# A decoder layer on one core: cross steps reordered, value groups paired, router operations joined, first norm moved to ScalarE

## The chip, the cores and the metric

One core of a Trainium2 chip runs the whole kernel. The metric is device microseconds of one execution, the median over runs. TensorE (PE) multiplies, VectorE (DVE), ScalarE (ACT) and GpSimd (POOL) do the elementwise work, SyncE (SP) issues most DMAs. Each engine runs its own list of instructions in order and waits on semaphores.

## The reference

Input `x` and a context are 64 batches of 128 tokens by 256. One layer, each step with a residual and a layer norm without weights behind it:

```
x = layernorm(x + attn(x))          # 16 heads of 16, rope, causal
x = layernorm(x + xattn(x, ctx))    # two one-head attentions and a gate
x = layernorm(x + ffn(x))           # 16 experts, 512 tokens each

xattn: c = softmax(Qc Ks^T / 16) Vs ; s = softmax(Qs Kc^T / 16) Vc
       gate = sigmoid([c, s] Wg^T + bg) ; gate * c + (1 - gate) * s
ffn:   xn = x / sqrt(mean(x^2) + eps) * norm_weight
       logits = xn Wr^T + br ; probs = softmax(logits)
       each expert takes its 512 tokens of highest logit, runs fc1, gelu, fc2;
       outputs are weighted with probs and divided by the sum of their weights
```

## The kernel before, in words

The program has three stages. `decoder_attention` does both attentions, their norms and the router for all batches; `choose_tokens` finds each expert's 512 tokens; the expert stage gathers, multiplies and scatters. The diff lies in `decoder_attention` alone.

That stage works on groups of G = 2 batches, 32 groups. A pass `i` of its loop overlaps five groups: self-attention of group i, the projections of i + 1 and i + 2, the first norm and cross features of i - 1, the cross attention and gate of i - 2, the router of i - 3. A pass has eight steps, s = 0 to 7 (batch j = s // 4, unit t = s % 4 of four heads). Every engine has its own `body(i)` in which the order of its work is written out by hand, step by step; semaphores connect them. Nothing reorders it.

TensorE's step begins with `transpose_probs` of this step, `scores` of two steps ahead and `weigh_values` of the step before (four products of 128x32, one per head, into four column strips of the array), then what else the step has. Products whose operands are split into a high and a low part go through `split_product`, so line 564 stands for many of them. Bank 2 holds the transposed probabilities, banks 3 and 4 the attention outputs, bank 5 takes turns for projections, transposes of roped q and k, of `x1` and of `xn`, and the router; banks 6 and 7 belong to the cross attention.

Steps that the prediction names:
- `cross_scores` (L779) needs `values_out` (VectorE, L1243), which adds a bias to what `cross_values` made. In VectorE's step 0 stand `qk_out` (L1135, which empties bank 5 of the q/k projection), `values_out(0, 0)`, the copy of the probabilities (L1168), `maxima` (L1159), `cross_maxima` (L1250), `norm1_stats` (L1197 to L1203, up to the variance), `values_out(1, 0)`.
- GpSimd's pass starts with `norm1_root` (L500, L502), which waits for that variance; rope follows (L458 to L471), then the split of x, the context, gate ends, the root and rope of the second batch.
- `transpose_qk` (L606) needs rope; `cross_weigh` (L798) needs ScalarE's copy `cross_probs_out` (L1016).
- The first norm `norm1` (L1213) is a `tensor_scalar` on VectorE; it makes `x1`, which `transpose_x1` (L692) transposes in step 5. ScalarE's `x1T_out` (L972, L975) takes the result to `x1T_raw`, VectorE's `x1T_low` (L1219) makes its low part. Behind that on VectorE come the gate, the second norm's statistics, GpSimd's roots for it (L513 to L523), `norm2`, `rms_norm` (L1314) and the next pass's `qk_out`.
- The router works per batch: `router_maximum` (L1323, L1325), exponentials on ScalarE (L1061), `router_probs` (L1332 to L1335).

Of the kernel before, what the change touches and what calls it, by code (L numbers as in the profile page):

```python
# [66 lines left out]
def decoder_attention(nc, d, qk_dram, x2_dram, rows_dram, logits_dram, probs):  # L67


    with ExitStack() as ctx:  # L70
# [19 lines left out]

        bqkv = sb("bqkv", [P, 3 * D])
# [33 lines left out]
        probs_T = sb("probs_T", [P, 2, HU, T])  # L125
# [7 lines left out]
        rstd1 = sb("rstd1", [P, 2, 1])  # L133
        x1 = sb("x1", [P, G, D])
# [10 lines left out]
        mixed = sb("mixed", [P, 2, 2, D])  # L145
# [67 lines left out]
        rstd1_ready = sem("rstd1_ready")  # L213
# [118 lines left out]
        def _(sp):  # L332
# [40 lines left out]
            def body(i):  # L373
                if isinstance(i, int) and i < -1:
                    return
                back = i - 1 if isinstance(i, int) else sp.snap(i - 1)
                if exists(i - 3):
                    for j in range(G):
                        n = G * (i - 3) + j
                        need(sp, x2_ready, n + 1)  # L380
                        sp.dma_start(x2_dram[:, bass.ts(n, 1), :], x2[:, j:j + 1, :]).then_inc(x2_stored[j], 16)
                load_x(sp, i + 2, 0)
                load_x(sp, i + 2, 1)
                if exists(i - 1):
                    need(sp, xscores_done, G * (i - 1))
                    sp.dma_start(cT_raw[:], d["cT"][:, :, bass.ts(back, GT)]).then_inc(cT_loaded, 16)
                spread(i + 1, 0)
                if exists(i - 3):
                    need(sp, lgT_ready, i - 2)
                    sp.dma_start(logits_dram[:, bass.ts(i - 3, GT)], lgT[:]).then_inc(lgT_stored, 16)  # L390
                    for j in range(G):
                        n = G * (i - 3) + j
                        need(sp, row_ready, n + 1)
                        sp.dma_start(rows_dram[:, bass.ts(n, 1), :], row[:, j:j + 1, :]).then_inc(row_stored[j], 16)
                if exists(i):

                    need(sp, pre1_ready, G * i)
                    sp.dma_start(xb[:], d["x"][:, bass.ts(i, G), :]).then_inc(x_loaded, 16)
                spread(i + 1, 1)
# [7 lines left out]
        def _(pool):  # L407
# [85 lines left out]
            def norm1_root(g, j):  # L493

                if not exists(g):
                    return
                n = G * g + j
                need(pool, x1_ready, n - 1)
                need(pool, var1_ready, n + 1)
                pool.tensor_tensor(rstd1[:, j], mv1[:, j, 1:2], eps_col[:], ALU.add).then_inc(pool1, 1)  # L500
                need(pool, pool1, n + 1)
                pool.tensor_tensor(rstd1[:, j], rstd1[:, j], minus_half[:], ALU.pow).then_inc(rstd1_ready, 1)  # L502
# [52 lines left out]
        def _(pe):  # L555
# [36 lines left out]
            def transpose_qk(g, j):  # L592
# [3 lines left out]
                if j == 0:  # L596

                    need(pe, v_ready, G * g)
                    need(pe, lg_step, G * (g - 3))
# [40 lines left out]
            def weigh_values(g, j, t):  # L640
# [3 lines left out]
                if t == 0:  # L644
                    need(pe, v_ready, n + 1)

                    need(pe, pre1_ready, n - 1)
                need(pe, (probsT_even, probsT_odd)[t % 2], UNITS // 2 * n + t // 2 + 1)
                last = None
                for h in range(HU):  # L650
                    last = pe.matmul(bank[3 + j][2 * HD * h:2 * HD * (h + 1), t * T:(t + 1) * T], v_aug[:, j, HU * t + h, :],  # L651
                                     probs_T[:, t % 2, h], start=True, stop=True)
# [192 lines left out]
            def router_T(g):  # L845
# [3 lines left out]
                need(pe, lg_step, G * (g + 1))  # L849
# [9 lines left out]
            def body(i):  # L859
# [3 lines left out]
                for s in range(G * UNITS):  # L863
                    transpose_probs(*unit(i, s))
                    scores(*unit(i, s + 2))
                    weigh_values(*unit(i, s - 1))
                    if s == 0:
                        cross_scores(i - 2, 0)
                        cross_values(i - 2, 1, 0)
                        for j in range(G):  # L870
                            transpose_xn(i - 3, j)
                    if s == 1:
# [5 lines left out]
                    if s == 2:  # L878
                        transpose_cross(i - 2, 0)
                        transpose_heads(i - 1, 1)  # L880
                        cross_weigh(i - 2, 0)
                        transpose_qk(i + 1, 0)
# [31 lines left out]
        def _(act):  # L914
# [18 lines left out]
            def probs_out(g, j, t):  # L933
# [3 lines left out]
                need(act, av_done, u - 1)  # L937
                need(act, probsT_done, u + 1)
                act.activation(probs_T[:, 1].rearrange("p h t -> p (h t)"), bank[2][:], ACT.Copy).then_inc(probsT_odd, 1)
# [10 lines left out]
            def out_evacuate(g, j):  # L950
# [4 lines left out]
                need(act, av_done, UNITS * (n + 1))  # L955
                act.activation(outT[:, j].rearrange("p u t -> p (u t)"), bank[3 + j][:], ACT.Copy).then_inc(outT_ready, 1)

            def heads_out(g, j):
# [5 lines left out]
                act.activation(headsT[:, j, 0].rearrange("p c t -> p (c t)"), bank[3 + j][:, 0:D], ACT.Copy).then_inc(headsT_high, 1)  # L964

# [89 lines left out]
            def router_exponentials(g, j):  # L1055
# [3 lines left out]
                need(act, row_ready, n - 1)  # L1059
                need(act, lmax_ready, n + 1)  # L1060
# [11 lines left out]
            def body(i):  # L1072
                for s in range(G * UNITS):
# [3 lines left out]
                    if s == 2:  # L1077
                        cross_probs_out(i - 2, 0)
                    if s == 3:
# [26 lines left out]
                    if s == 4:  # L1106
                        out_evacuate(i, 0)
                        mixed_out(i - 2, 1)
                    if s == 5:
# [12 lines left out]
        def _(dve):  # L1122
# [14 lines left out]
            def v_out(g, j):  # L1137
# [3 lines left out]
                need(dve, av_done, UNITS * (n - 1))  # L1141
# [20 lines left out]
            def probs_out(g, j, t):  # L1162
# [3 lines left out]
                need(dve, av_done, u - 1)  # L1166
                need(dve, probsT_done, u + 1)
                dve.tensor_copy(probs_T[:, 0].rearrange("p h t -> p (h t)"), bank[2][:]).then_inc(probsT_even, 1)  # L1168
# [21 lines left out]
            def norm1_stats(g, j):  # L1190
# [9 lines left out]
                need(dve, rstd1_ready, n - 1)  # L1200
# [4 lines left out]
            def norm1(g, j):  # L1205
# [3 lines left out]

                need(dve, kept, g)  # L1210
                need(dve, x1T_done, g)
                need(dve, rstd1_ready, n + 1)
                dve.tensor_scalar(x1[:, j], pre1[:, j], mv1[:, j, 0:1], rstd1[:, j], ALU.subtract, ALU.mult).then_inc(x1_ready, 1)  # L1213
# [102 lines left out]
            def router_maximum(g, j):  # L1316
                if not exists(g):
                    return
                n = G * g + j
                need(dve, lexp_ready, n - 1)  # L1320
                need(dve, lgT_done, g)
                need(dve, lg_done, G * (g + 1))
                dve.tensor_tensor(lg[:, j], bank[5][:, D + j * E:D + (j + 1) * E], br[:], ALU.add).then_inc(lg_step, 1)  # L1323
                need(dve, lg_step, n + 1)
                dve.tensor_reduce(out=lmax[:, j], in_=lg[:, j], axis=AX_X, op=ALU.max, negate=True).then_inc(lmax_ready, 1)  # L1325

            def router_probs(g, j):
                if not exists(g):
                    return
                n = G * g + j  # L1330
                need(dve, lexp_ready, n + 1)
                dve.reciprocal(lrec[:, j], lsum[:, j]).then_inc(lrec_ready, 1)  # L1332
                need(dve, lrec_ready, n + 1)
                dve.tensor_scalar(row[:, j, D:ROW], lexp[:, j], lrec[:, j], None, ALU.mult)
                dve.tensor_scalar(probs[:, bass.ts(n, 1), :].rearrange("p o e -> p (o e)"), lexp[:, j], lrec[:, j], None, ALU.mult).then_inc(row_ready, 1)  # L1335

            def body(i):
                for s in range(G * UNITS):
# [3 lines left out]
                    if s == 2:  # L1342
                        v_out(i, 1)
                        for j in range(G):
                            router_maximum(i - 3, j)
# [10 lines left out]
                    if s == 0:  # L1356
                        cross_maxima(i - 2, 0)
                        norm1_stats(i - 1, 0)
                        values_out(i - 2, 1, 0)
                    if s == 1:  # L1360
                        normalise_heads(i - 1, 1)
                        cross_maxima(i - 2, 1)
                        norm1(i - 1, 0)
# [6 lines left out]
                    if s == 4:  # L1370
                        for j in range(G):
                            router_probs(i - 3, j)
                        v_out(i + 1, 0)
                        norm1(i - 1, 1)
# [832 lines left out]
```

## Time and profile before

| | |
|---|---|
| runs | 1898.46, 1894.02, 1895.81 us; median 1895.81 |
| profiled execution | 1899.69 us, span 1897.8 us |
| TensorE busy | 1572.4 us, 83% of the span |
| VectorE, ScalarE, GpSimd busy | 1459.4, 950.4, 1065.6 us |
| attention stage | to about 1240 us |
| token choice, experts | about 1240 to 1320, from 1320 |

Busy time is the union of an engine's instructions. In a row of the time line the two numbers ahead are start and duration in us of a merged run of like instructions, `x` their count, and the bracket is the idle time of the engine just before, with what ended it. A float32 product leaves two records, so a group of four value products is x8.

### The profile page before, as it was taken

To read this page: it belongs to the slowest core of one execution; us is meant where nothing else is said; L and a number is where in the kernel's file an instruction comes from. 1 tells how busy PE (TensorE), PEld (TensorE's weight loads), DVE (VectorE), ACT (ScalarE), POOL (GpSimd) and SP (SyncE) were. 2 spreads that over 40 slices of the span, in tenths; PEclk is the share of its full clock that TensorE was granted. 3 is DMA by queue.
4 is the path that set the end of the run, shared out by engine and by line. 5 is a ranking of instruction groups with operands and counts; after the bars stand their busy time and mean duration, and the time that the engine had idled before them with its cause. 6 is when DMAs were issued, how large, how long until landed. Compare 5 with 4: busy or idle time off the path is not lost. (4 is left out here: it accounts for less than half of the span.)

```text
span 1897.8 us, 41605 instructions
## 1 busy us (share of the span) xinstructions
PE 1572.4 (83%) x12341; PEld 1375.2 (72%) x12466; DVE 1459.4 (77%) x3491; ACT 950.4 (50%) x2607; POOL 1065.6 (56%) x1467
## 2 busy tenths in 40 slices
PE   5899999999999999999999999711349999999950
PEld 4788888888888888888888888610238887888850
DVE  4588888888888888888888878668938787777735
ACT  2556656665665665666566566300224444333416
POOL 4555555655555565565555563300047888888733
PEclk8899999999999999999999999955669999999985
DMA  5433333343333333243333332010034554445428
GB/s 178 119 86 118 110 108 103 112 112 91 119 107 108 103 112 117 89 126 107 98 115 111 108 98 80 30 36 0 1 98 133 138 123 126 131 112 137 106 36 341
DMA packets 152993, 203.22 MB, mean 107 GB/s; under 512 B 27936, under 2 KB 130208, under 8 KB 147184
## 3 DMA queue, kind: packets, MB, share of 16 engines
q1 hardware_dynamic: 136880, 176.88, 29.6%
q0 software_dynamic: 14336, 17.35, 5.3%
q10 hardware_dynamic: 1728, 8.39, 1.1%
q8 instruction: 24, 0.39, 0.1%
q14 instruction: 25, 0.20, 0.0%
HBM read 134.28 MB, written 68.26 MB: 107 GB/s over the span
## 5 line engine op out<-in xcount | busy, mean ns | idle before, releaser
L929 ACT ACTIVATE probs_a<-bank,nmax 128x128 f32<-128x128 f32 x1024 | 297.1, 400 | 11.8 <-DVE nmax L1159 10.8
L1910 PE MATMUL cbank<-xeT,w 128*128 128x512 f32 x768 | 197.4, 416 | 31.1 <-ACT h_full L1964 25.8
L1964 ACT ACTIVATE h_full<-cbank,b 128x512 f32<-128x512 f32 x128 | 88.1, 688 | 237.4 <-PE cbank L1910 181.0
L1910 PEld LDWEIGHTS cbank<-xeT,w 128*128 128x128 f32 x768 | 151.4, 200 | 72.3 <-ACT h_full L1964 31.4
L1159 DVE TENSOR_REDUCE nmax<-bank 128x4 f32<-128x512 f32 x256 | 174.3, 681 | 13.3 <-PE bank L622 12.9
L1927 PE MATMUL cbank<-w,h 128*128 128x256 f32 x1536 | 183.8, 280 | 0.6 <-DVE h L2008 0.6
L1927 PEld LDWEIGHTS cbank<-w,h 128*128 128x128 f32 x1536 | 180.7, 188 | 1.8 <-DVE h L2008 1.0
L637 PE MATMUL bank<-ident,probs_a 128*128 128x128 f32 x1024 | 154.7, 274 | 0.3 <-DVE probs_T L1168 0.2
L622 PE MATMUL bank<-kstack,qstack 128*128 128x256 f32 x512 | 150.9, 376 | 1.4 <-ACT probs_a L929 1.4
L637 PEld LDWEIGHTS bank<-ident,probs_a 128*128 128x128 f32 x1024 | 122.3, 142 | 10.1 <-issue 0.6
L1862 POOL DMA_INDIRECT x_rows<-y,scatter_rows x64 | 107.6, 1681 | 18.0 <-issue 18.0
L564 PE MATMUL bank<-wqk,xT 128*128 128x512 f32 x384 | 106.3, 413 | 12.4 <-DVE wv L1127 10.2
L2006 DVE CAST h<-h_full 128x512 fp32r<-128x512 f32 x128 | 84.8, 663 | 37.6 <-ACT h_full L1964 37.1
L651 PE MATMUL bank<-probs_T,v_aug 128*32 128x128 f32 x2048 | 109.5, 286 | 0.0
L513 POOL TENSOR_TENSOR rrms<-mv,eps_col 128x2 f32<-128x2 f32 x32 | 6.2, 194 | 180.7 <-DVE mv L1297 180.7
L622 PEld LDWEIGHTS bank<-kstack,qstack 128*128 128x128 f32 x512 | 98.4, 192 | 9.7
L564 PE MATMUL bank<-wg,mixedT 128*128 128x256 f32 x768 | 103.4, 283 | 2.3 <-DVE mixedT L1271 2.3
L500 POOL TENSOR_TENSOR rstd<-mv,eps_col 128x1 f32<-128x1 f32 x64 | 12.2, 190 | 163.7 <-DVE mv L1203 163.7
L274 POOL TENSOR_TENSOR pool_pad<-eps_col 1x1 f32<-1x1 f32 x128 | 30.4, 238 | 127.3 <-DMA cT_raw<-in_cT 126.6
L564 PEld LDWEIGHTS bank<-wg,mixedT 128*128 128x128 f32 x768 | 95.8, 188 | 4.5 <-DVE mixedT L1271 4.3
L458 POOL TENSOR_TENSOR by_cos<-qkb,rope_cos 128x512 f32<-128x512 f32 x64 | 82.1, 1283 | 26.7 <-DVE qkb L1135 26.7
L2008 DVE TENSOR_TENSOR h<-h_full,h 128x512 fp32r<-128x512 f32 x128 | 89.0, 695 | 4.4
(267 smaller groups left out, 4484.4 us busy)
## 6 DMA issues: line engine op xcount, KB each, us to landing
qk_halves<-qkT SPq DMA_DIRECT2D x64, 512.0 KB, 2.7
w_raw<-in_w SPq DMA_DIRECT2D x32, 1024.0 KB, 4.9
qstack<-qk_halves SPq DMA_DIRECT2D x192, 128.0 KB, 2.9
kstack<-qk_halves SPq DMA_DIRECT2D x384, 64.0 KB, 2.8
normed_rows<-row SPq DMA_DIRECT2D x64, 136.0 KB, 1.8
xT_raw<-in_xT SPq DMA_DIRECT2D x64, 128.0 KB, 2.4
xb<-in_x SPq DMA_DIRECT2D x32, 256.0 KB, 2.7
cT_raw<-in_cT SPq DMA_DIRECT2D x32, 256.0 KB, 3.0
```

What stands on the lines that cost most here:

```text
L564: last = pe.matmul(out, stationary(a, c), moving(b, c), start=(k == 0 and c == 0), stop=(k == len(PASSES) - 1 and c == chunks - 1))
L622: last = pe.matmul(bank[t % 2][:, k * 2 * T:(k + 1) * 2 * T], qstack[:, j, tile, :], kstack[:, j, :, tile, :], start=False, stop=(k == 1))
L637: last = pe.transpose(bank[2][:, h * T:(h + 1) * T], probs_a[:, t, h], ident[:])
L651: last = pe.matmul(bank[3 + j][2 * HD * h:2 * HD * (h + 1), t * T:(t + 1) * T], v_aug[:, j, HU * t + h, :], probs_T[:, t % 2, h], start=Tr ...
L929: last = act.activation(probs_a[:, t, h], bank[t % 2][:, h * T:(h + 1) * T], ACT.Exp, bias=nmax[:, UNITS * j + t, h:h + 1])
L1159: dve.tensor_reduce(out=nmax[:, UNITS * j + t], in_=bank[t % 2][:].rearrange("p (h k) -> p h k", h=HU), axis=AX_X, op=ALU.max, negate=True ...
L1862: pool.indirect_dma_start(sum_all, bass.IndirectOffsetOnAxis(ap=scatter_rows[:, k, q:q + 1], axis=0), y[:, k, q], None, compute_op=ALU.add ...
L1910: last = pe.matmul(bank[m % 2][:], w1[:, k, a, c, m * P:(m + 1) * P], xeT[:, b, c, :], start=(s == 0 and c == 0), stop=(s == 2 and c == DC ...
L1927: last = pe.matmul(bank[5 + q % 2][:, 0:D], h[:, k, a, m, q * P:(q + 1) * P], w2[:, k, b, m, :], start=(s == 0 and m == 0), stop=(s == 2 a ...
L1964: act.activation(h_full[:, m % 2], bank[m % 2][:], ACT.Gelu, bias=b1[:, k, m:m + 1]).then_inc(gelu_ready, 1)
L2006: dve.tensor_copy(h[:, k, 0, m], h_full[:, m % 2]).then_inc(h_high, 1)
L2008: dve.tensor_tensor(h[:, k, 1, m], h_full[:, m % 2], h[:, k, 0, m].bitcast(F32), ALU.subtract).then_inc(h_ready, 1)
```

## The change

- TensorE, step 0: `cross_scores(0)` goes behind `cross_values(1, 0)` and the `xn` transposes. Step 2: `transpose_qk(0)` goes ahead of `cross_weigh(0)`. VectorE, step 0: `values_out(1, 0)`, `norm1_stats`, `cross_maxima` in this order.
- `weigh_values` takes two units at a time, in the even steps, so a group has eight products; `probs_T` has a slot for each of four units instead of two. `av_done` counts pairs.
- `router_maximum` and `router_probs` handle both batches in one operation each; the multiplications by a per-partition scalar become `tensor_tensor` with a broadcast operand. SP's row stores and ScalarE's exponentials wait for both batches.
- `norm1` goes to ScalarE as `x1 = pre1 * rstd1 + shift1`, in step 2 and step 4; VectorE makes `shift1 = -mean * rstd1` (128x1) in its place, as `shift`.
- `mixed` moves into the buffer `shared`.

The diff without declarations and unchanged context:

```diff
+mixed_at = 4 * GT + G * 2 * VW
+mixed = shared[:, mixed_at:mixed_at + G * 2 * D].rearrange("p (j s n) -> p j s n", j=G, s=2)
...
-probs_T = sb("probs_T", [P, 2, HU, T])
+probs_T = sb("probs_T", [P, UNITS, HU, T])
...
-                need(sp, row_ready, n + 1)
+                need(sp, row_ready, i - 2)
...
-        pool.tensor_tensor(rstd1[:, j], rstd1[:, j], minus_half[:], ALU.pow).then_inc(rstd1_ready, 1)
+        pool.tensor_tensor(rstd1[:, j], rstd1[:, j], minus_half[:], ALU.pow).then_inc(rstd1_made, 1)
...
-            need(pe, lg_step, G * (g - 3))
+            need(pe, lg_step, g - 3)
...
-    def weigh_values(g, j, t):
-        if not exists(g):
-            return
-        n = G * g + j
-        if t == 0:
+    def weigh_values(g, j, half):
+        if not exists(g):
+            return
+        n = G * g + j
+        if half == 0:
-        need(pe, (probsT_even, probsT_odd)[t % 2], UNITS // 2 * n + t // 2 + 1)
-        last = None
-        for h in range(HU):
-            last = pe.matmul(bank[3 + j][2 * HD * h:2 * HD * (h + 1), t * T:(t + 1) * T], v_aug[:, j, HU * t + h, :],
-                             probs_T[:, t % 2, h], start=True, stop=True)
+        need(pe, probsT_even, UNITS // 2 * n + half + 1)
+        need(pe, probsT_odd, UNITS // 2 * n + half + 1)
+        last = None
+        for t in (2 * half, 2 * half + 1):
+            for h in range(HU):
+                last = pe.matmul(bank[3 + j][2 * HD * h:2 * HD * (h + 1), t * T:(t + 1) * T], v_aug[:, j, HU * t + h, :],
+                                 probs_T[:, t, h], start=True, stop=True)
...
-        need(pe, lg_step, G * (g + 1))
+        need(pe, lg_step, g + 1)
...
-            weigh_values(*unit(i, s - 1))
+            if s % 2 == 0:
+                g, j, t = unit(i, s - 1)
+                weigh_values(g, j, t // 2)
-                cross_scores(i - 2, 0)
+                cross_scores(i - 2, 0)
...
+                transpose_qk(i + 1, 0)
-                transpose_qk(i + 1, 0)
...
-        need(act, av_done, u - 1)
+        need(act, av_done, 2 * (G * g + j) + t // 2 - 1)
-        act.activation(probs_T[:, 1].rearrange("p h t -> p (h t)"), bank[2][:], ACT.Copy).then_inc(probsT_odd, 1)
+        act.activation(probs_T[:, t].rearrange("p h t -> p (h t)"), bank[2][:], ACT.Copy).then_inc(probsT_odd, 1)
...
-        need(act, av_done, UNITS * (n + 1))
+        need(act, av_done, 2 * (n + 1))
...
+    def norm1(g, j):
+        if not exists(g):
+            return
+        n = G * g + j
+        need(act, kept, g)
+        need(act, x1T_done, g)
+        need(act, shift1_ready, n + 1)
+        act.activation(x1[:, j], pre1[:, j], ACT.Identity, scale=rstd1[:, j], bias=shift1[:, j]).then_inc(x1_ready, 1)
...
-        need(act, row_ready, n - 1)
-        need(act, lmax_ready, n + 1)
+        need(act, row_ready, g)
+        need(act, lmax_ready, g + 1)
...
+                norm1(i - 1, 0)
...
+                norm1(i - 1, 1)
...
-        need(dve, av_done, UNITS * (n - 1))
+        need(dve, av_done, 2 * (n - 1))
...
-        need(dve, av_done, u - 1)
+        need(dve, av_done, 2 * (G * g + j) + t // 2 - 1)
-        dve.tensor_copy(probs_T[:, 0].rearrange("p h t -> p (h t)"), bank[2][:]).then_inc(probsT_even, 1)
+        dve.tensor_copy(probs_T[:, t].rearrange("p h t -> p (h t)"), bank[2][:]).then_inc(probsT_even, 1)
...
-        need(dve, rstd1_ready, n - 1)
+        need(dve, shift1_ready, n - 1)
-    def norm1(g, j):
-        if not exists(g):
-            return
-        n = G * g + j
-        need(dve, kept, g)
-        need(dve, x1T_done, g)
-        need(dve, rstd1_ready, n + 1)
-        dve.tensor_scalar(x1[:, j], pre1[:, j], mv1[:, j, 0:1], rstd1[:, j], ALU.subtract, ALU.mult).then_inc(x1_ready, 1)
+    def shift(g, j):
+        if not exists(g):
+            return
+        n = G * g + j
+        need(dve, x1_ready, n - 1)
+        need(dve, rstd1_made, n + 1)
+        dve.scalar_tensor_tensor(shift1[:, j], mv1[:, j, 0:1], -1.0, rstd1[:, j], ALU.mult, ALU.mult).then_inc(shift1_ready, 1)
...
-    def router_maximum(g, j):
-        if not exists(g):
-            return
-        n = G * g + j
-        need(dve, lexp_ready, n - 1)
+    def router_maximum(g):
+        if not exists(g):
+            return
+        both = [P, G, E]
+        need(dve, lexp_ready, G * g)
-        dve.tensor_tensor(lg[:, j], bank[5][:, D + j * E:D + (j + 1) * E], br[:], ALU.add).then_inc(lg_step, 1)
-        need(dve, lg_step, n + 1)
-        dve.tensor_reduce(out=lmax[:, j], in_=lg[:, j], axis=AX_X, op=ALU.max, negate=True).then_inc(lmax_ready, 1)
-    def router_probs(g, j):
-        if not exists(g):
-            return
-        n = G * g + j
-        need(dve, lexp_ready, n + 1)
-        dve.reciprocal(lrec[:, j], lsum[:, j]).then_inc(lrec_ready, 1)
-        need(dve, lrec_ready, n + 1)
-        dve.tensor_scalar(row[:, j, D:ROW], lexp[:, j], lrec[:, j], None, ALU.mult)
-        dve.tensor_scalar(probs[:, bass.ts(n, 1), :].rearrange("p o e -> p (o e)"), lexp[:, j], lrec[:, j], None, ALU.mult).then_inc(row_ready, 1)
+        dve.tensor_tensor(lg[:], bank[5][:, D:D + G * E].rearrange("p (j e) -> p j e", j=G), br[:].unsqueeze(1).to_broadcast(both),
+                          ALU.add).then_inc(lg_step, 1)
+        need(dve, lg_step, g + 1)
+        dve.tensor_reduce(out=lmax[:], in_=lg[:], axis=AX_X, op=ALU.max, negate=True).then_inc(lmax_ready, 1)
+    def router_probs(g):
+        if not exists(g):
+            return
+        both = [P, G, E]
+        need(dve, lexp_ready, G * (g + 1))
+        dve.reciprocal(lrec[:], lsum[:]).then_inc(lrec_ready, 1)
+        need(dve, lrec_ready, g + 1)
+        dve.tensor_tensor(row[:, :, D:ROW], lexp[:], lrec[:].to_broadcast(both), ALU.mult)
+        dve.tensor_tensor(probs[:, bass.ts(g, G), :], lexp[:], lrec[:].to_broadcast(both), ALU.mult).then_inc(row_ready, 1)
...
-                for j in range(G):
-                    router_maximum(i - 3, j)
+                router_maximum(i - 3)
...
+                values_out(i - 2, 1, 0)
+                norm1_stats(i - 1, 0)
-                norm1_stats(i - 1, 0)
-                values_out(i - 2, 1, 0)
-                norm1(i - 1, 0)
+                shift(i - 1, 0)
...
-                for j in range(G):
-                    router_probs(i - 3, j)
+                router_probs(i - 3)
-                norm1(i - 1, 1)
+                shift(i - 1, 1)
```

## Rows read from the trace of the kernel before

**Rows 1.** Stages: busy us (and instructions) of each engine, clock, DMA share, GB/s.

```profile
200.00:1100.00 900.00, 857.45 (x7316) 751.46 (x7413) 751.97 (x1844) 559.07 (x1794) 525.17 (x857) 1.00 0.35 108
```

**Rows 2.** TensorE's waits, 200 to 1100 us: total us, times, longest.

```profile
PE bank L779 <- DVE shared L1243: 34.7, 25, 1.5
...
PE bank L798 <- ACT xprobs_T L1016: 7.9, 25, 0.3
```

**Rows 3.** Time line of TensorE at three cross scores: start, duration, names, count, idle before.

```profile
133.17 0.68 PE L779 MATMUL bank<-cT_raw,shared 128*128 128x128 f32 x4 [1.44 <-DVE shared L1243]
...
648.32 0.49 PE L779 MATMUL bank<-cT_raw,shared 128*128 128x128 f32 x2 [1.49 <-DVE shared L1243]
...
1158.72 0.46 PE L779 MATMUL bank<-cT_raw,shared 128*128 128x128 f32 x2 [1.96 <-DVE shared L1243]
```

**Rows 4.** Time line of TensorE around one value group.

```profile
600.55 0.28 PE L622 MATMUL bank<-kstack,qstack 128*128 128x256 f32 x1
...
600.76 0.43 PE L651 MATMUL bank<-probs_T,v_aug 128*32 128x128 f32 x8
...
600.89 0.29 PE L651 MATMUL bank<-probs_T,v_aug 128*32 128x128 f32 x4
...
601.11 0.33 PE L670 MATMUL bank<-ident,heads 128*128 128x128 f32 x1
```

**Rows 5.** Time line of TensorE, one pass from `x1` transposes to `x1` transposes.

```profile
596.06 0.60 PE L692 MATMUL bank<-ident,x 128*128 128x128 f32 x4
...
609.50 0.43 PE L651 MATMUL bank<-probs_T,v_aug 128*32 128x128 f32 x8
...
611.34 0.71 PE L779 MATMUL bank<-cT_raw,shared 128*128 128x128 f32 x4 [1.41 <-DVE shared L1243]
...
612.26 0.98 PE L564 MATMUL bank<-wxv,x1T 128*128 128x258 f32 x6
...
613.08 0.60 PE L832 MATMUL bank<-ident,row 128*128 128x128 f32 x4
...
620.15 1.13 PE L798 MATMUL bank<-shared,xprobs_T 128*128 128x256 f32 x4 [0.32 <-ACT xprobs_T L1016]
...
621.12 0.60 PE L606 MATMUL bank<-ident,roped 128*128 128x128 f32 x4
...
632.68 0.60 PE L692 MATMUL bank<-ident,x 128*128 128x128 f32 x4
```

**Rows 6.** Time line of VectorE, steps 0 and 1 of that pass.

```profile
610.28 0.68 DVE L1135 TENSOR_TENSOR qkb<-bank,bqkv 128x512 f32<-128x512 f32 x1
...
610.88 0.41 DVE L1243 TENSOR_TENSOR shared<-bank,bxv 128x258 f32<-128x258 f32 x1
...
612.54 0.42 DVE L1250 TENSOR_REDUCE xnmax<-bank 128x2 f32<-128x256 f32 x1
...
613.45 0.41 DVE L1197 TENSOR_TENSOR pre<-bank,xb 128x256 f32<-128x256 f32 x1
...
614.46 0.18 DVE L1203 BATCH_NORM_AGGREGATE mv<-stats 128x2 f32<-128x6 f32 x1
```

**Rows 7.** Time line of GpSimd, the last operation of the first batch's rope.

```profile
618.79 0.73 POOL L471 TENSOR_TENSOR roped<-by_sin,by_cos 128x256 f32<-128x256 f32 x1
```

**Rows 8.** Time line of ScalarE around `x1T_raw` in two passes.

```profile
596.79 0.61 ACT L972 ACTIVATE x1T_raw<-bank 128x512 f32<-128x512 f32 x1
...
634.20 0.40 ACT L1046 ACTIVATE gate_z<-gate_z 128x256 f32<-128x256 f32 x1
...
634.50 0.57 ACT L972 ACTIVATE x1T_raw<-bank 128x512 f32<-128x512 f32 x1
```

**Rows 9.** Groups of VectorE, 200 to 1100 us: count, busy us, mean ns, idle before.

```profile
L1213 DVE TENSOR_SCALAR x<-pre,mv,rstd 128x256 f32<-128x256 f32 x49 | 45.0, 919 | 0.0
...
L1335 DVE TENSOR_SCALAR probs<-lexp,lrec 128x16 f32 x48 | 29.2, 608 | 0.0
...
L1256 DVE TENSOR_SCALAR xbias<-xnmax,shared 128x1 f32<-128x1 f32 x100 | 22.7, 268 | 5.4
```

More of the change, by code:

```diff
@@ L133, in decoder_attention @@
         rstd1 = sb("rstd1", [P, 2, 1])
+        shift1 = sb("shift1", [P, 2, 1])
         x1 = sb("x1", [P, G, D])
@@ L144, in decoder_attention @@
         xprobs_T = sb("xprobs_T", [P, 2, 2, T])
-        mixed = sb("mixed", [P, 2, 2, D])
         mixedT = sb("mixedT", [P, 2, 2, 2 * DC, T], F32R)
@@ L212, in decoder_attention @@
         pool1 = sem("pool1")
-        rstd1_ready = sem("rstd1_ready")
+        rstd1_made = sem("rstd1_made")
+        shift1_ready = sem("shift1_ready")
         x1_ready = sem("x1_ready")
```

## The prediction

> **What bounds the kernel now.** I read the stages first, then TensorE's waits, then one pass of its time line, then the other engines along the chain that ends its wait. In the attention stage TensorE is busy 857 of 900 us at a granted clock of 1.00, the upper level of 2.4 GHz [rows 1]; the reader is to see that no other engine there comes above 752. The diff touches this stage alone; token choice and expert stage are taken as unchanged. The list of waits has just two entries [rows 2]: the cross scores wait for VectorE's `values_out` (34.7 us in 25 passes, 1.39 each), and the weighing of the cross values waits for ScalarE's copy `xprobs_T` (7.9 us, 0.32 each). Both come once a pass: 1.71 us.
>
> The first regular cross-score wait ends at 133.17, the last at 1158.72, with 28 passes between [rows 3]: 36.63 us a pass. Without the two waits TensorE alone would need 36.63 - 1.71 = 34.92.
>
> **Part 1, paired value groups.** A group of four value products costs TensorE more than it streams. From the last score matmul (600.55) to the next foreign one (601.11) pass 0.56 us [rows 4]; between full-array matmuls the step is 0.82/6 = 0.14 (six products from 612.26 to 613.08 [rows 5]). So a group costs 0.42, of which the step from its first four records to its second four is only 0.13 (600.76 to 600.89 [rows 4]). The rest is getting into and out of the narrow shape. A pair is two such groups in a row: 0.42 + 2 x 0.13 = 0.68 in place of 0.84, 0.16 saved, and with four pairs a pass 0.64. No row shows two groups back to back. The bounds are 0 (the second group pays its entry again) and 0.29 a pair (it adds one step only); I take 0.16, since the steps inside one group are the nearest row. The four `probs_T` slots only loosen the waits of the two copies. TensorE's own pass becomes 34.92 - 0.64 = 34.28: the floor.
>
> **Part 2, the order at step 0.** Now the group at 609.50 is followed by the wait until 611.34 [rows 5]. With the new order the group takes its 0.35 (600.76 to 601.11 [rows 4]), the pair adds 0.26, the cross values take 0.82: 610.93. Then come the `xn` transposes, which need bank 5 emptied by `qk_out`: 610.28 + 0.68 = 610.96 [rows 6]. So TensorE goes on at about 611.0, and the scores behind them find `values_out` done (610.88 + 0.41 [rows 6]). The wait of 1.39 shrinks to some 0.1 here. Likewise `cross_weigh` gets the four q/k transposes ahead of it, which cover its 0.32.
>
> **Part 3, what is late next.** The q/k transposes are moved ahead of `cross_weigh`, so they come earlier by its 0.97 us (620.15 to 621.12 [rows 5]), and they need GpSimd's rope. GpSimd runs rope behind the root of the first norm, so it starts when VectorE's variance lands (614.46 + 0.18 = 614.64 [rows 6]) and ends at 618.79 + 0.73 = 619.52 [rows 7], 4.88 later. The edit on VectorE takes `cross_maxima` out from ahead of that variance (0.91, 612.54 to 613.45) and puts a `values_out` in (0.41, as at 610.88 [rows 6]): the variance lands at 614.14, rope ends at 619.02, the transposes start at about 619.07 (0.05 is the signal's way, as from 611.29 to 611.34 above). That is later than TensorE would like, so a ring sets the pass, not the floor:
> - from the `x1` transposes (596.06 [rows 5]) over ScalarE's `x1T_raw` (596.79 [rows 8]), VectorE and GpSimd to the q/k transposes: 619.07 - 596.06 = 23.01;
> - from there to the next `x1` transposes, now 632.68 - 621.12 = 11.56 [rows 5]; plus 0.97 for `cross_weigh`, now behind; minus two value groups that go (0.84), plus 0.26 for the one that becomes a pair: 11.95.
>
> Together 34.96, 0.68 above the floor.
>
> **Part 4, the first norm on ScalarE.** VectorE loses two `tensor_scalar` of 0.919 [rows 9] and gets two 128x1 products (`shift`). No row has a 128x1 operation with two SBUF tensors; the nearest are `xbias`, 128x1, at 0.268, and the removed operation in the same place, 0.919 [rows 9]. I take 0.6, the middle. ScalarE gets two 128x256 operations; from the `tanh` at 634.20 to the next start at 634.50 such a one takes 0.30 [rows 8]. The second stands in ScalarE's queue ahead of logits, `mixedT`, four exponentials, a probability copy, `tanh` and `x1T_raw`, all of which wait while it waits for `shift`, and `x1T_raw` is on the ring. The pass of 632.68 shows the price of a late `x1T_raw`: it starts 1.82 after the transposes, against 0.73 in the pass of 596.06 [rows 5, 8], yet the cross scores start 648.32 - 632.68 = 15.64 after them against 15.28 [rows 3, 5]. So 1.09 us late cost 0.36; I put the rest down to VectorE operations that then miss GpSimd's. New on this way are 0.30 (`norm1`) and 0.27 to 0.92 (`shift`) behind the copy `v_out`, but the router's products ahead of `v_out` shrink. I take half of the 0.36: ring 35.14. The first `norm1` stands ahead of exponentials that TensorE needs next; rope holds TensorE just there, and covers it. Without that cover it costs its 0.30.
>
> The Trainium skill (SBUF — State Buffer, "SBUF: two separate sides") says that VectorE and GpSimd share a port pair as an exclusive lock, and that a VectorE operation with two SBUF inputs waits out a GpSimd operation that reads SBUF. By it both `shift` operations would cost like the removed ones, and the pass would be 35.3; with `xbias` as the measure it would be 35.0. The removed one's 0.919 [rows 9] speaks for the rule, but has another shape.
>
> **Part 5, router in one.** Ten small VectorE operations become five. `probs` costs 0.608 for 128x16 [rows 9]; one for both batches saves about that much VectorE time, at step 4, where VectorE feeds `v_out` and `shift`. Bounds: 0 (the product with a broadcast operand is held up twice as long) and 1.2 a pass (both copies' worth); on the ring it is counted only in the half above. TensorE's router transposes, SP's row stores and the logits now follow both batches, later by less than the 0.6, and nothing of this stage waits for those.
>
> **The sum.** (36.63 - 35.14) x 28 = 42 us. About six passes at the two ends have value groups but other waits: 6 x 0.64 = 4. Together 46. The profiled execution took 1899.7 us (span 1897.8), 3.9 above the median of 1895.8: 1899.7 - 46 = 1853.7, and by the median 1850.
>
> **Rivals.**
> - *The floor.* The variance or rope land some 0.7 sooner than I put them, because VectorE's operations on the ring miss GpSimd's more often, and only TensorE's own 34.28 is left: 2.35 x 28 + 4 = 70, 1826. For: TensorE was 95% busy. Against: rope's 4.88 are serial.
> - *Pairs save nothing.* Each half drains. In the ring a group of 0.42 in place of 0.26: 35.30, and nothing at the ends: 37 us, 1859. Against: 0.13 between the fours.
> - *ScalarE as the new wait.* The first `norm1` ahead of the exponentials and the second ahead of the `x1` transposes cost 0.3 each: 35.74, 25 + 4 us, 1867. For: both stand in the queue before work that TensorE waits for. Against: ScalarE was busy 559 of 900 us [rows 1].
> - *The ring grows past the old pass (slower).* The second `shift`, behind the router products and `v_out`, meets GpSimd's rope products, and ScalarE's whole queue stands behind it. I let each us of `x1T_raw` beyond the late pass above (34.96 + 0.36 = 35.32 at 1.82) cost a full one. At 1.82 + 1.31 = 3.13 us after the transposes the gain is gone; at 4.0 the pass is 37.50: 0.87 x 28 = 24 us slower, 1920. For: one `shift` and two products held up by 0.65 each (0.919 - 0.268) with `norm1` bring 0.73 to 2.98. Against: all three would have to be caught in nearly every pass.
>
> **Chances.** Forecast 0.54, floor 0.18, pairs 0.06, ScalarE 0.14, slower 0.08; 0.02 of the last and 0.01 of the ScalarE case end within no change. The forecast's own range is a pass of 34.9 to 35.5, 1844 to 1860; with the floor and the ScalarE case, 1820 to 1878. This kernel's time is told from no change beyond 0.2% (3.8 us): faster 0.91, the same 0.03, slower 0.06.
>
> **What would show it.** Right: the 1.4 and 0.3 us waits gone; a wait of 0.3 to 0.9 us before the q/k transposes with GpSimd's rope as releaser; value groups of 16 records, 0.8 us from last score to next; a pass near 35.1. Wrong: the pass at 34.3 with no such wait (the ring was shorter), or a wait on ScalarE ahead of the `x1` transposes or of the transposes of the probabilities (part 4 too cheap), or pairs that take 0.84.

## The result

The changed kernel took 1872.51 us (median of 4, 1869.21 to 1875.68) against 1896.37 before: ratio 0.9884, interval 0.9859 to 0.9909. That is some 22 us less; the forecast was 46 less, with 1844 to 1860 as its own range. The sign and the place were right, the size was half.

The stage after the change, as [rows 1] (columns as there), and TensorE's waits from 200 to 1100 us, as [rows 2]:

```profile
200.00:1100.00 900.00, 860.44 (x7566) 767.45 (x7567) 721.99 (x1756) 598.85 (x1879) 537.76 (x875) 1.00 0.37 111
```

```profile
PE bank L838 <- DVE qkb L1155: 18.2, 26, 0.7
...
PE bank L610 <- POOL roped L475: 10.0, 25, 0.4
...
PE bank L568 <- DVE gate_z L1297: 7.1, 22, 0.4
...
PE bank L814 <- ACT shared L1047: 4.1, 25, 0.2
```

The two old waits are gone. Four others stand in their place: the `xn` transposes wait for `qk_out` (18.2 us), the q/k transposes for rope (10.0), the features for `gate_out` (7.1), the transposes of `mixed` for ScalarE (4.1): 39.4 in 25 passes, 1.58 each, against 1.71 before. VectorE is 30 us less busy, ScalarE 40 more.

The pass, as [rows 3]: two `xn` transposes 24 passes apart, (1062.24 - 200.71)/24 = 35.90 us; forecast 35.14, before 36.63.

```profile
200.71 0.33 PE L838 MATMUL bank<-ident,row 128*128 128x128 f32 x1 [0.71 <-DVE qkb L1155]
...
1062.24 0.33 PE L838 MATMUL bank<-ident,row 128*128 128x128 f32 x1 [0.71 <-DVE qkb L1155]
```

The value group, as [rows 4], time line of TensorE:

```profile
600.87 0.28 PE L626 MATMUL bank<-kstack,qstack 128*128 128x256 f32 x1
...
601.07 0.65 PE L657 MATMUL bank<-probs_T,v_aug 128*32 128x128 f32 x16
...
601.65 0.33 PE L795 MATMUL bank<-ident,xprobs 128*128 128x128 f32 x1
```

And a step without a group:

```profile
597.04 0.28 PE L626 MATMUL bank<-kstack,qstack 128*128 128x256 f32 x1
...
597.16 0.60 PE L667 MATMUL bank<-ident,outT 128*128 128x128 f32 x4
```

From the last score to the next foreign matmul a pair takes 0.78; a step without a group goes on after 0.12. A single group took 0.56 [rows 4]. So a pair saves 2 x 0.56 - 0.78 - 0.12 = 0.22, not 0.16, and TensorE's own pass falls by 0.9, not 0.64.

Now one turn of what the pass hangs on, first VectorE, then GpSimd, ScalarE, SP and TensorE (time lines, as [rows 5 to 8]; the last fence is VectorE in the kernel before):

```profile
597.51 0.18 DVE L1223 BATCH_NORM_AGGREGATE mv<-stats 128x2 f32<-128x6 f32 x1
...
611.94 0.42 DVE L1163 TENSOR_TENSOR v_aug<-bank,bqkv 128x256 f32<-128x256 f32 x1 [0.22 <-PE bank L568]
...
612.43 1.17 DVE L1231 SCALAR_TENSOR_TENSOR shift<-mv,rstd 128x1 f32<-128x1 f32 x1
...
618.02 0.72 DVE L1237 TENSOR_TENSOR x1T<-x1T_raw,x1T 128x512 fp32r<-128x512 f32 x1 [1.49 <-ACT x1T L993]
...
618.67 0.95 DVE L1306 SCALAR_TENSOR_TENSOR diff<-gate_z,diff 128x256 f32<-128x256 f32 x1
...
619.65 0.85 DVE L1309 SCALAR_TENSOR_TENSOR pre<-diff,base 128x256 f32<-128x256 f32 x1
...
633.48 0.18 DVE L1223 BATCH_NORM_AGGREGATE mv<-stats 128x2 f32<-128x6 f32 x1
```

```profile
601.85 0.72 POOL L475 TENSOR_TENSOR roped<-by_sin,by_cos 128x256 f32<-128x256 f32 x1
...
603.13 0.73 POOL L441 TENSOR_TENSOR xT<-xT_raw,xT 128x256 fp32r<-128x256 f32 x1
...
608.05 0.18 POOL L278 TENSOR_TENSOR pool_pad<-eps_col 1x1 f32<-1x1 f32 x1 [4.20 <-DMA cT_raw<-in_cT]
...
611.76 0.56 POOL L506 TENSOR_TENSOR rstd<-rstd,minus_half 128x1 f32<-128x1 f32 x1
...
612.29 1.29 POOL L462 TENSOR_TENSOR by_cos<-qkb,rope_cos 128x512 f32<-128x512 f32 x1
```

```profile
613.71 0.60 ACT L982 ACTIVATE x<-pre,shift,rstd 128x256 f32<-128x256 f32 x1 [1.86 <-DVE shift L1231]
...
616.44 0.40 ACT L1064 ACTIVATE gate_z<-gate_z 128x256 f32<-128x256 f32 x1
...
616.75 0.57 ACT L990 ACTIVATE x1T_raw<-bank 128x512 f32<-128x512 f32 x1
```

```profile
604.04 0.54 SPq L343 DMA_DIRECT2D xT_raw<-in_xT  x1
...
604.84 0.54 SPq L390 DMA_DIRECT2D cT_raw<-in_cT  x1
```

```profile
602.72 0.63 PE L610 MATMUL bank<-ident,roped 128*128 128x128 f32 x4 [0.41 <-POOL roped L475]
...
606.33 0.66 PE L814 MATMUL bank<-ident,shared 128*128 128x128 f32 x4 [0.17 <-ACT shared L1047]
...
614.85 0.60 PE L698 MATMUL bank<-ident,x 128*128 128x128 f32 x4
```

```profile
636.89 0.41 DVE L1288 SCALAR_TENSOR_TENSOR diff<-gate_z,diff 128x256 f32<-128x256 f32 x1
...
637.34 0.42 DVE L1291 SCALAR_TENSOR_TENSOR pre<-diff,base 128x256 f32<-128x256 f32 x1
```

Read it as a ring, a chain of waits that comes back to its start one pass later. The variance lands at 597.69; GpSimd's rope ends at 602.57, the split of x at 603.86; only then does SP issue the next load of x (604.04) and behind it the context load (604.84), for which GpSimd stands idle until 608.05, 4.20 us; the second root ends at 612.32, and `by_cos` runs until 613.58. VectorE's second `shift` starts at 612.43 and takes 1.17: it ends with `by_cos`. `norm1` follows at 613.71 on ScalarE, which had waited 1.86, then ScalarE's queue, `tanh` at 616.44 and `x1T_raw` at 616.75, 1.90 after the `x1` transposes at 614.85. VectorE has idled 1.49 for it, and the two gate operations behind it take 0.95 and 0.85; in the kernel before, in the pass with the late copy of [rows 8], they took 0.41 and 0.42 (last fence). The next variance lands at 633.66: 35.97, one pass. TensorE does not set it: in all passes from 200 to 1060 us `x1T_raw` starts 3.16 to 3.18 after the second batch's `by_cos` ends, while the `x1` transposes start anywhere from 1.15 to 1.60 after it, and the next variance lands 16.88 to 16.92 after `x1T_raw` starts.

### The profile page after: what moved, and what is told of

The parts are those of the page before. It is cut to its first block and busy times, and to the rows that moved or that the text cites. A ratio compares the mean times of both kernels' runs of the same rounds, so it can differ in the third digit from the quotient of the medians.

```text
span 1869.7 us, 41711 instructions
## 1 busy us (share of the span) xinstructions
PE 1548.9 (83%) x12466; PEld 1370.8 (73%) x12466; DVE 1398.6 (75%) x3331; ACT 986.1 (53%) x2671; POOL 1066.2 (57%) x1467
## 3 DMA queue, kind: packets, MB, share of 16 engines
q0 software_dynamic: 14336, 17.35, 5.4%
## 5 line engine op out<-in xcount | busy, mean ns | idle before, releaser
L622 PE MATMUL bank<-mask,ident_bf 128*128 128x512 bf16 x256 | 98.3, 384 | 1.0 <-DMA kstack<-qk_halves 1.0
```

The lines of the kernel that those rows point to most:

```text
L622: pe.matmul(bank[t % 2][:], ident_bf[:], mask[:].rearrange("p h k -> p (h k)"), start=True, stop=False)
```

## The experiments

For each kernel the pass is the mean distance of the `x1` transposes on TensorE's time line between 200 and 1060 us (22 to 24 passes; before 36.67 this way, changed 35.90). Ratios are to the kernel before, run on the same chip.

| kernel | median us | ratio, interval | pass |
|---|---|---|---|
| order alone | 1853.12 | 0.9786, 0.9762 to 0.9810 | 35.29 |
| order, router; norm on VectorE, single groups | 1852.99 | 0.9801, 0.9777 to 0.9824 | 35.32 |
| order, router, pairs; norm on VectorE | 1836.37 | 0.9701, 0.9677 to 0.9725 | 34.87 |
| the change (all four) | 1872.51 | 0.9884, 0.9859 to 0.9909 | 35.90 |

The ring of part 3, from one pass's `x1` transposes to the next, can be read off every trace in four links: to the start of `x1T_raw`; from there until the first batch's variance lands; from there to the start of the q/k transposes, which wait for rope in all kernels but the one before; from there to the next `x1` transposes. Means in us over these passes:

| kernel | to `x1T_raw` | to the variance | to the q/k transposes | to the `x1` transposes |
|---|---|---|---|---|
| forecast of part 3 | 0.73 | 17.35 | 4.93 | 11.95 |
| before | 1.00 | 17.63 | 6.47 | 11.57 |
| order alone | 0.72 | 17.08 | 5.02 | 12.47 |
| the change | 1.83 | 16.90 | 5.02 | 12.15 |
| `shift` with one SBUF tensor | 1.21 | 16.89 | 5.02 | 12.14 |
| single groups | 1.17 | 16.87 | 5.02 | 12.83 |
| copy early | 0.72 | 17.93 | 5.02 | 12.17 |
| `tanh` and copy early | 0.72 | 16.92 | 5.02 | 12.16 |
| first batch's norm on VectorE | 2.02 | 16.87 | 5.02 | 12.30 |
| context load early | 1.21 | 16.06 | 5.01 | 12.16 |
| norm on VectorE | 1.22 | 16.96 | 5.02 | 11.68 |
| norm on VectorE, context load early | 1.21 | 16.07 | 5.01 | 11.67 |

**The norm back on VectorE** (`norm1` there as in the kernel before, `shift` gone, the rest of the change kept):

```diff
-                        shift(i - 1, 0)
+                        norm1(i - 1, 0)
...
-                        shift(i - 1, 1)
+                        norm1(i - 1, 1)
```

> The changed kernel, but the first norm back on VectorE as one tensor_scalar; all else of the change stays. Theory (late copy): ScalarE's x1T_raw starts 1.83 us after the x1 transposes because norm1 waits in ScalarE's queue for shift; without it, x1T_raw comes again about 0.75 after them, the chain behind it is about 1.0 earlier, and the pass falls from 35.90 to about 35.0: some 25 us less than the changed kernel, 1847. Rival (the pairs and the order gave less than worked out, the copy's lateness is only a symptom): the pass stays at 35.9 and the time near 1872.

1836.37, ratio 0.9701, pass 34.87, the `gate_z` and `mixed` waits gone from the list. The theory held in kind: `x1T_raw` comes 1.22 after the transposes, not 0.75, and the time is 35 us less than the changed kernel's, not 25. With it holds the forecast without its norm term: the ring of part 3 was put at 34.96. So moving the norm cost 0.018 of the time, some 35 us. By the links, 0.61 of its 1.03 us a pass lies between the `x1` transposes and `x1T_raw`, 0.47 between the q/k and the `x1` transposes.

**`shift` with one SBUF tensor:**

```diff
-dve.scalar_tensor_tensor(shift1[:, j], mv1[:, j, 0:1], -1.0, rstd1[:, j], ALU.mult, ALU.mult)
+dve.tensor_scalar(shift1[:, j], mv1[:, j, 0:1], rstd1[:, j], -1.0, ALU.mult, ALU.mult)
```

> The changed kernel with shift written as tensor_scalar (mean times a pointer scalar times -1), so it has one SBUF tensor in place of two. Theory (port lock): the second shift takes 1.17 us only because it has two SBUF tensors and waits out GpSimd's by_cos; with one it takes about 0.27, norm1 and x1T_raw come 0.9 earlier, the pass is 35.0 to 35.2, 20 to 25 us less than the changed kernel. Rival (the wait is for something else, the root or the copy before it): shift stays near 1.2, the pass at 35.9.

1852.41, 0.9787 (0.9762 to 0.9813), pass 35.25: 18 us less than the changed kernel, just under what the theory gave. The operation by its tile from 400 to 1000 us, first changed, then this (durations in ns: min/median/max):

```profile
L1231 DVE SCALAR_TENSOR_TENSOR shift<-mv,rstd x33: 447/471/1176, 421.6 to 996.2; 128x1 f32<-128x1 f32 x33
```

```profile
L1231 DVE TENSOR_SCALAR shift<-mv,rstd x34: 201/208/216, 413.7 to 989.4; 128x1 f32<-128x1 f32 x34
```

The same arithmetic on 128x1 takes 201 to 216 ns with a pointer scalar (an operand of one value per partition), 447 to 1176 with a second tensor. From 200 to 1100 us each of the 50 `shift` of the changed kernel ends 0.01 to 0.03 us after an operation of GpSimd; here the second one runs through `by_cos` and ends 0.8 to 0.95 ahead of it. The two-tensor form is not slow by itself: the only one that no GpSimd operation overlapped, in the run with the context load early below, took 149 ns. So it is GpSimd that holds `shift`, and the hold is worth 0.65 us a pass.

The hold alone is not what the move added, though. With the norm on VectorE, `norm1` in the same place is held by `by_cos` as well (VectorE, then GpSimd):

```profile
527.70 1.26 DVE L1221 TENSOR_SCALAR x<-pre,mv,rstd 128x256 f32<-128x256 f32 x1 [0.54 <-POOL rstd L506]
```

```profile
527.53 1.28 POOL L462 TENSOR_TENSOR by_cos<-qkb,rope_cos 128x512 f32<-128x512 f32 x1
```

But there ScalarE's queue does not stand behind it: `x1T_raw` starts 1.82 after `by_cos` ends, against 3.17 in the changed kernel and 2.51 with the free `shift` (means).

**Single groups in the changed kernel:**

```diff
-                    if s % 2 == 0:
-                        g, j, t = unit(i, s - 1)
-                        weigh_values(g, j, t // 2)
+                    weigh_values(*unit(i, s - 1))
...
```

> The changed kernel with value groups of one unit again, in every step; the four slots of probs_T stay. Theory (a pair saves 0.16 and on the ring a group moved away saves 0.58): the pass is 0.4 to 0.6 longer than 35.90, 11 to 17 us more than the changed kernel. Rival (pairs save nothing, each half drains): same time as the changed kernel within 4 us.

1872.78, 0.9891 (0.9867 to 0.9916), pass 35.89: nothing, a miss. TensorE does pay for the groups, 882.72 us busy against 860.44, 0.89 a pass, but out of its waits: the last link is 0.68 longer, the first 0.66 shorter.

```profile
200.00:1100.00 900.00, 882.72 (x7480) 764.43 (x7580) 716.85 (x1758) 599.41 (x1885) 538.34 (x880) 1.00 0.37 110
```

With the norm on VectorE the same edit costs:

> The version with the first norm on VectorE (1836), but with value groups of one unit. Theory (the ring runs from the v product over v_out and ScalarE's queue to x1T_raw, beside TensorE's step 5, so only the groups of steps 3 and 4 count): pass 34.9 to 35.1 against 34.87, up to 8 us more. Rival (a pair is worth the 0.58 that it takes off TensorE's way): pass 35.4 to 35.5, 16 to 18 us more.

1852.99, pass 35.32 against 34.87: 0.45, nearer the rival's 0.58 than the theory's 0.03 to 0.23. So pairs do save, and in the changed kernel the saving is lost: TensorE is not on its ring. That was the first sign of it.

**Order alone**, the three moves of the change's first point, on the kernel before:

> The kernel before with the new order of TensorE's and VectorE's cross steps alone. Theory (ring): x1T_raw as in the kernel before (0.99 late on average), the ring about 23.1 to 23.4 up to the q/k transposes and 11.56 + 0.97 behind, 35.6 to 35.9 a pass: 20 to 28 us less than before, as much as the whole change. Rival (the order only pays together with the pairs): under 8 us less than before.

1853.12, 0.9786, pass 35.29, 39 us less, more than the theory gave. TensorE then waits 0.2 us a pass. The router joined adds nothing that can be told (second row of the first table); but in both kernels TensorE waits no more than 0.3 us a pass, so less work on VectorE had little room to show.

**ScalarE's copy early:**

```diff
                        mixedT_out(i - 2, 1)
+                        x1T_out(i - 1)
...
                        gate_tanh(i - 2, 0)
-                        x1T_out(i - 1)
```

> The changed kernel with ScalarE's x1T_out put right behind mixedT_out of the second batch, ahead of four exponentials, a probability copy and a tanh. Theory (the late copy stretches the ring): x1T_raw 0.75 to 0.9 after the x1 transposes in place of 1.83, pass 34.9 to 35.2, 18 to 28 us less than the changed kernel. Rival (port contention behind the copy takes the time back, or another chain takes over): pass 35.6 or more.

1868.42, 0.9879 (0.9859 to 0.9898), pass 35.84: a miss for the theory as I had it. `x1T_raw` came 0.72 after the transposes, but the link behind it grew by 1.03: VectorE now waited at the next operation, for the `tanh` (VectorE's waits, us in total, times, longest):

```profile
DVE diff L1306 <- ACT gate_z L1064: 27.3, 25, 1.2
```

The same edit with the norm on VectorE was no faster than without it:

> The version with the first norm on VectorE and x1T_out early. Theory: x1T_raw 0.75 in place of 1.22, pass 34.4 to 34.5, some 11 us less than 1836; TensorE's own work of 33.9 to 34.3 is then close. Rival (another chain): 34.8 or more.

1844.28, 0.9741 (0.9720 to 0.9763), pass 34.99 against 34.87. The theory missed; there too VectorE waited for the `tanh`, 22 us in those passes. So the queue had two ways onto VectorE. Both moved, in the changed kernel:

```diff
                        mixedT_out(i - 2, 1)
+                        gate_tanh(i - 2, 0)
+                        x1T_out(i - 1)
...
-                        gate_tanh(i - 2, 0)
-                        x1T_out(i - 1)
```

> The changed kernel with ScalarE's first tanh and x1T_out both put right behind mixedT_out of the second batch, ahead of the exponentials and the probability copy. Theory (ScalarE's queue behind norm1 is on the ring by two ways, x1T_raw and the tanh; moving the copy alone left the tanh late): x1T_raw 0.75 after the x1 transposes and no wait for the tanh, pass 34.8 to 35.1, 22 to 30 us less than the changed kernel. Rival (ScalarE's queue is not on the ring): pass 35.6 or more.

1837.66, 0.9697 (0.9676 to 0.9719), pass 34.81, 35 us less than the changed kernel and more than the theory gave: ScalarE's queue is on the ring.

**The first batch's norm alone back on VectorE**, ScalarE's `norm1(i - 1, 0)` gone:

```diff
-                        shift(i - 1, 0)
+                        norm1_here(i - 1, 0)
...
```

> The changed kernel with the first batch's norm back on VectorE and the second's left on ScalarE. Theory (two separate costs: the first norm1 delays exponentials and mixed_out in ScalarE's queue by 0.48 a pass, the second delays x1T_raw by 0.55): pass about 35.4, 13 us less than the changed kernel. Rival (all of the cost is in the second): pass 35.9, same time as the changed kernel.

1877.02, 0.9922 (0.9904 to 0.9940), pass 36.21, not faster. The two costs that I had assumed don't add. Here `shift` waited for the root, 0.56 a pass, and was then held by `by_cos` (groups and waits of VectorE):

```profile
L1230 DVE SCALAR_TENSOR_TENSOR shift<-mv,rstd 128x1 f32<-128x1 f32 x25 | 28.8, 1151 | 14.1 <-POOL rstd L506 14.1
...
DVE shift L1230 <- POOL rstd L506: 14.1, 25, 1.2
```

The cost of the first `norm1` did go: the transposes of `mixed` start 3.15 after the q/k transposes, in the changed kernel 3.62. But `x1T_raw` still starts 3.16 after `by_cos` ends, and the context reached GpSimd later, 3.52 after SP issued its load against 3.16 (means), which accounts for the 0.31 that the pass is longer; why the load took longer is not shown. That is what pointed at GpSimd, whose second root and rope come when they come, whatever is done on ScalarE and TensorE.

**The context load early**, the changed kernel with SP's two loads exchanged:

```diff
                 load_x(sp, i + 2, 0)
-                load_x(sp, i + 2, 1)
                 if exists(i - 1):
                     need(sp, xscores_done, G * (i - 1))
                     sp.dma_start(cT_raw[:], d["cT"][:, :, bass.ts(back, GT)]).then_inc(cT_loaded, 16)
+                load_x(sp, i + 2, 1)
```

> The changed kernel with SP's load of the context put ahead of its second load of x, so that GpSimd no longer waits some 4 us for it. Theory (the ring runs past TensorE: rope, split of x, context load, second root, by_cos, shift held by by_cos, norm1, ScalarE's queue, x1T_raw, and back to the variance): second root and by_cos come about 3 us earlier, shift meets another, shorter operation or none, pass 35.1 to 35.5, 12 to 22 us less than the changed kernel. Rival (the ring runs over the v product on TensorE and v_out): shift ends as late as before, pass 35.8 to 36.0.

1828.70, 0.9656 (0.9635 to 0.9678), pass 34.44: by the ratios 0.0228 x 1894 = 43 us less than the changed kernel, more than the theory gave. By the links, 0.62 of the 1.46 lies ahead of `x1T_raw` and 0.84 between it and the variance. GpSimd's wait for the context, 103.9 us in 25 passes in the changed kernel (first fence), is gone but for one (second), and the wait for `mixed` that comes instead is short:

```profile
POOL pool_pad L278 <- DMA cT_raw<-in_cT: 103.9, 25, 4.4
```

```profile
POOL pool_pad L278 <- DMA cT_raw<-in_cT: 3.2, 1, 3.2
...
POOL diff L485 <- ACT shared L1047: 11.4, 25, 0.5
```

`shift` fell to 380 ns on average, and both gate operations behind `x1T_low` to 0.42, as GpSimd's work no longer falls on them:

```profile
L1231 DVE SCALAR_TENSOR_TENSOR shift<-mv,rstd 128x1 f32<-128x1 f32 x53 | 20.2, 380 | 0.0
...
L1306 DVE SCALAR_TENSOR_TENSOR diff<-gate_z,diff 128x256 f32<-128x256 f32 x52 | 21.7, 418 | 0.0
...
L1309 DVE SCALAR_TENSOR_TENSOR pre<-diff,base 128x256 f32<-128x256 f32 x52 | 22.1, 425 | 1.9
```

**The same with the norm on VectorE**, and then with `tanh` and copy early too:

> The version with the first norm on VectorE (1836) and the context load early. Theory (there x1T_raw waits for TensorE's transposes of mixed and ScalarE's queue, not for GpSimd's root): pass 34.7 to 34.9, within 5 us of 1836. Rival (GpSimd's root holds this version too, VectorE waits 0.52 for it each pass): pass 34.3 to 34.5, 10 to 16 us less.

1816.27, 0.9591 (0.9570 to 0.9611), pass 33.97: the theory missed, and even the rival gave too little. GpSimd's lateness held the version with the norm on VectorE as well, by another way than the root: all of the 0.90 lies between `x1T_raw` and the variance (16.96 to 16.07), where VectorE's operations had met GpSimd's.

> The version with the first norm on VectorE, the context load early and tanh and x1T_out early. Theory: x1T_raw 0.75 in place of 1.22 without a late tanh, pass 34.3 to 34.6, 8 to 16 us less than 1836. Rival (TensorE's own work, about 33.9 and some, or the rope is by then the bound): 34.8 or more.

1810.82, 0.9557 (0.9536 to 0.9577), pass 33.93, lower than theory and rival had it. It has the lowest median of the kernels run; its interval overlaps that of the one before it. TensorE's waits from 200 to 1100 us are three single ones:

```profile
PE bank L641 <- ACT probs_T L947: 0.7, 1, 0.7
...
PE bank L804 <- ACT xprobs_T L1024: 0.3, 1, 0.3
...
PE bank L610 <- POOL roped L475: 0.2, 1, 0.2
```

So 33.93 is TensorE's own pass: 34.92 of [rows 2, 3] less 4 x 0.22 is 34.04. The floor that part 1 put at 34.28 is there, 0.35 lower.

## Why the prediction was half right

- **Part 1 (pairs), right in kind, undersized.** Forecast 0.16 a pair, measured 0.22: two more sets of records add 0.78 - 0.56 = 0.22, not 0.26, and a step without a group goes on after 0.12, not 0.14. In the changed kernel the saving is worth nothing (single groups, 35.89), with the norm on VectorE 0.45 a pass.
- **Part 2 (order), right.** Both waits went; alone the order is worth 39 us. The remaining wait at the `xn` transposes was 0.7, not 0.1, because the ring was later.
- **Part 3 (a ring sets the pass), right for the kernel without the norm's move.** 34.96 forecast, 34.87 measured there. That it came so near is in part luck: against the sum, `x1T_raw` is 0.49 later, the way to the variance 0.39 shorter, the way to the q/k transposes 0.09 longer and the last link 0.27 shorter. The wait for rope, 0.40, lies in the 0.3 to 0.9 that was to show it, but it stands in kernels with passes from 33.97 to 35.90 and doesn't tell how long the ring is.
- **Part 4 (the norm on ScalarE), the step that failed.** It was costed at half of 0.36 a pass; it costs 35.90 - 34.87 = 1.03. Three things in it were wrong. The first `norm1` was put at nothing, covered by TensorE's wait for rope; but ScalarE's results that it delays are needed after that wait, and the transposes of `mixed` start 3.62 behind the q/k transposes instead of 3.16: 0.46, where 0.30 had been named for a norm without cover. Then I took the price of a late `x1T_raw` from a pass in which the operations behind it ran in 0.41 and 0.42, and assumed that this would recur; in the changed kernel the copy is late by as much (1.83 as the mean of 24 passes, 1.90 above) and they still take 0.95 and 0.85, because GpSimd's work is late with it. And the ring that I drew ran from rope through TensorE to the `x1` transposes, 11.95. Putting `shift` and `norm1` ahead of `x1T_raw` closed another, past TensorE: rope, split, context load, second root, `by_cos`, `shift`, `norm1`, queue. The single groups (no change), `shift` without the lock (-0.65), ScalarE's queue shortened (-1.09) and the context load early (-1.46) fit that ring. The first doesn't fit one over TensorE, and neither does the fixed 3.17 from `by_cos` to `x1T_raw`; of the last, 0.84 lies on a link that both rings share.
- **The slower rival** named this mechanism, the second `shift` held by rope with ScalarE's queue behind it, and put `x1T_raw` at 2.98 for three operations caught. One was, 1.83 was measured, and I had counted that as nearly free. The mechanism deserved to be the likeliest case, at its own price.
- **The rival *ScalarE as the new wait*** came nearest, 1867, and half of it is shown: the first `norm1` costs 0.46, for its 0.3. The other half was put ahead of the `x1` transposes; no wait stands there, the second `norm1` delays `x1T_raw` behind them.
- **The measure for `shift`.** It was put at 0.6 and took 0.81 in the mean, 0.46 for the first and 1.15 for the second. The removed `norm1`, with its 0.919, has one SBUF tensor and two pointer scalars, so it did not speak for a rule on two SBUF inputs, as the prediction has it.
- **Part 5 (router), right that it hardly counts**, as far as it was tried: 0.9801 against 0.9786, inside both intervals, in kernels whose pass is near TensorE's own.

The 0.38 us that are left of the norm's 1.03 once `shift` is free of the lock go to the first `norm1` in ScalarE's queue (0.46, less 0.07 on the link to the variance): the transposes of `mixed` start 3.61 after the q/k transposes there too, against 3.16 with the norm on VectorE and 3.15 with the first batch's alone there. What is not settled is why the context load takes longer, 3.45 and 3.52 against 3.16, in those two runs.

## What to carry to other kernels

A part that moves work to a less busy engine must be priced by what its result now waits for and what is queued behind it there, link by link, until the chain returns to its start; if the ring closes without the busiest engine, nothing saved on that engine counts. Look for idle time on the engines that nobody calls the bottleneck: GpSimd's 4.2 us behind a load that SP issued late was worth twice what the whole change gained. And a price read from one pass holds only for the phase between engines which that pass had.

## What the runs showed of the hardware

A 128x1 product of two SBUF tensors on VectorE takes as long as the GpSimd operation beside it has left (447 to 1176 ns, ending 0.01 to 0.03 us after it; 149 ns with none beside it), the same product with one operand as pointer scalar 201 to 216. The Trainium skill (SBUF — State Buffer, "SBUF: two separate sides") has the lock for operations with two SBUF inputs; the trace agrees, for one element a partition too, and shows that a pointer scalar doesn't count as such an input here. A pointer scalar is no way out by itself: `norm1` on VectorE, one SBUF tensor of 128x256 with two pointer scalars, took 1.25 to 1.27 us beside the second `by_cos` and ended 0.14 to 0.16 after it. The same form as `norm2`, with only GpSimd's 128x2 operations beside it, took 0.41 in the same run. What makes `norm1` wait, no run here separates.
